# Causal mask of the maxima pass added by VectorE, and the maxima pass one unit behind the exp pass instead of three

### What does this kernel compute?

```python
q, k, v = proj(Wq), proj(Wk), proj(Wv)                 # (8, 16 heads, 512, 32)
scores = (q_r @ k_r.T + q_i @ k_i.T) / sqrt(16)
scores = where(tril(ones(512, 512)), scores, -inf)
probs = softmax(scores)
x = x + concat(probs @ v_r, probs @ v_i) @ Wo
x = x + _L0_xattn_ref(_layernorm(x), ctx, ctx)          # 16 x 16 scores for every token
x = x + _L0_ffn_ref(_layernorm(x), W, bias, a, b)
```

### Which lines change?

The mask matmul of the maxima pass is gone, and `scores` is split into `query_scores` (no mask) and `key_scores` (as before). VectorE takes each maximum by one `tensor_tensor_reduce` for each head and block: it adds the bf16 tile `causal` (zeros, with the triangle in its last 128 columns) to the scores, writes the sum back to the bank and keeps the maximum of the row. Ten operations a group over a whole bank, and two small ones that put the blocks' maxima together, become 16 operations of 128 to 512 columns. The maxima are no longer negated there; ScalarE negates them in its copy. `SHIFT` goes from 3 to 1, so that the last maximum of a group is taken at n = 0 and not n = 2; the transpose goes from n = 4 to 3, ScalarE's copy and the DMA from n = 5 to 3, and the products with the values start one unit later.

```diff
@@ -111,7 +111,7 @@
     SCALE = float(HD) ** -0.5
     assert D * G == P and D == 32 and NG == 4 and NT == 4 and CC == 2 and HD == 16 and T == 512
     UNITS = 10
-    SHIFT = 3
+    SHIFT = 1
     LN_PARTS = 2
     STACK_DMAS = 6
     PTR = 4
...
@@ -481,22 +480,27 @@
                             n += 1
                 last.then_inc(v_psum, 1)
-            def scores(bank, unit, lhs, rhs, slot, rows, key_side, done):
+            def query_scores(bank, unit, slot):
+
+                for h, blk, at, width in unit[0]:
+                    last = mm(bank[:, at:at + width], stack_q[0:STACK, slot, h, blk * P:(blk + 1) * P],
+                              stack_k[0:STACK, slot, h, 0:width], start=True, stop=True, skip_group_check=True)
+                last.then_inc(max_scored, 1)
+
+            def key_scores(bank, unit, slot):
                 parts, (col, count, step) = unit
                 for n, (h, blk, at, width) in enumerate(parts):
-                    first = blk * P if key_side else 0
-                    mm(bank[:, at:at + width], lhs[0:rows, slot, h, blk * P:(blk + 1) * P],
-                       rhs[0:rows, slot, h, first:first + width], start=(n == 0), stop=False,
+                    mm(bank[:, at:at + width], stack_k[0:STACK + 1, slot, h, blk * P:(blk + 1) * P],
+                       stack_q[0:STACK + 1, slot, h, blk * P:blk * P + width], start=(n == 0), stop=False,
                        skip_group_check=True)
-                mask = mask_k if key_side else mask_q
                 if count == 1:
-                    o, m = bank[:, col:col + P], mask[:, :]
+                    o, m = bank[:, col:col + P], mask_k[:, :]
                 else:
                     o = bank[:, :].rearrange("p (a n) -> p a n", n=P)[:, col // P:col // P + step // P + 1:step // P, :]
-                    m = mask[:, None, :].to_broadcast([P, 2, P])
-                mm(o, ident_b[:, :], m, start=False, stop=True, skip_group_check=True).then_inc(done, 1)
+                    m = mask_k[:, None, :].to_broadcast([P, 2, P])
+                mm(o, ident_b[:, :], m, start=False, stop=True, skip_group_check=True).then_inc(exp_scored, 1)
             def attend(units, slot, first_tile):
...
@@ -554,8 +558,7 @@
                         if st["C"]:
                             wait(pe, exp_done, n_exp_bank.up() - 2)
-                            scores(exp_bank[n % 2], KEY_UNITS[n], stack_k, stack_q, st["C"][1], STACK + 1,
-                                   True, exp_scored)
+                            key_scores(exp_bank[n % 2], KEY_UNITS[n], st["C"][1])
                         taken = max_unit(i, g, n)
                         if taken:
                             slot, unit = taken
...
@@ -563,30 +566,29 @@
                                 pe.wait_ge(stacked, n_stack.up(16 * STACK_DMAS))
                             wait(pe, max_taken, n_max_bank.up() - 2)
-                            scores(max_bank[unit % 2], QUERY_UNITS[unit], stack_q, stack_k, slot, STACK,
-                                   False, max_scored)
-                        if st["N"] and n == 0:
+                            query_scores(max_bank[unit % 2], QUERY_UNITS[unit], slot)
+                        if st["N"] and n == 1:
                             attend((8, 9), st["N"][1], first_tile - UNITS)
                         if st["C"]:
-                            if n == 2:
+                            if n == 3:
                                 if g % 2 == 0:
                                     pe.wait_ge(v_ready, n_v.up(2))
                                 wait(pe, acc_saved, n_acc.up() - 1)
-                            if n in (2, 4, 6, 8):
-                                attend((n - 2, n - 1), st["C"][1], first_tile)
+                            if n in (3, 5, 7, 9):
+                                attend((n - 3, n - 2), st["C"][1], first_tile)
                         if g == 1 and ok(i - 1) and n == 0:
                             output_projection(1)
                         if st["A"] and n in (1, 2):
                             if n == 1 and st["A"][1] == 0:
                                 pe.wait_ge(xt_ready, n_xt.up(CC))
                             project_qk(st["A"][1], n - 1)
-                        if st["M"] and n == 4:
-                            pe.wait_ge(max_ready, n_max_ready.up())
+                        if st["M"] and n == 3:
+                            pe.wait_ge(max_taken, n_max_ready.up(UNITS))
                             bank = take(0, max_row_ready, r_row)
                             nc.tensor.transpose(bank[0:G * NT, 0:P],
-                                                neg_max[:, st["M"][1] % 2, :, :].rearrange("p h t -> p (h t)"),
+                                                query_max[:, st["M"][1] % 2, :, :].rearrange("p h t -> p (h t)"),
                                                 ident[:, :]).then_inc(max_psum, 1)
                         if values_pair(i, g) and n in (0, 5):
                             project_v(values_pair(i, g)[1], n // 5)
...
@@ -675,7 +677,7 @@
                             src = late_scores if was_late(i, g) else head_probs[:, :, :]
                             nc.scalar.activation(head_probs[:, :, :], src, ACT.Exp,
                                                  scale=SCALE).then_inc(h_exp, 1)
-                        if st["N"] and n == 1:
+                        if st["N"] and n == 2:
                             act.wait_ge(pv_done, n_saved.up(UNITS))
                             wait(act, attn_ready, n_norm.up() - 1)
...
@@ -691,6 +693,15 @@
                         if g == 0 and ok(i - 3) and n in (2, 2 + 1):
                             layernorm(2, x2, x2n, n - 2)
+                        if st["M"] and n == 3:
+                            m_slot = st["M"][1]
+                            act.wait_ge(max_psum, n_row.up())
+                            wait(act, max_stacked, n_row_free.up(16) - 32)
+                            nc.scalar.activation(max_row[:, m_slot % 2, :], misc[0][0:G * NT, 0:P], ACT.Identity,
+                                                 scale=-1.0).then_inc(max_row_ready, 1)
+                            wait_apart(act, const_ready, (max_row_ready, n_row.now()))
+                            nc.scalar.dma_start(stack_q[STACK:STACK + 1, m_slot, :, :].bitcast(F32),
+                                                max_row[:, m_slot % 2, :].bitcast(F32)).then_inc(max_stacked, 16)
                         if st["N"] and n == 4:
                             act.wait_ge(acc_saved, n_norm.now())
                             if st["A"]:
...
@@ -708,14 +719,6 @@
                                 last = nc.scalar.activation(misc[1][half * 2 * D:(half + 1) * 2 * D, :], src, ACT.Exp,
                                                             scale=-1.0)
                             last.then_inc(inv_ready, 1)
-                        if st["M"] and n == 5:
-                            m_slot = st["M"][1]
-                            act.wait_ge(max_psum, n_row.up())
-                            wait(act, max_stacked, n_row_free.up(16) - 32)
-                            copy(max_row[:, m_slot % 2, :], misc[0][0:G * NT, 0:P]).then_inc(max_row_ready, 1)
-                            wait_apart(act, const_ready, (max_row_ready, n_row.now()))
-                            nc.scalar.dma_start(stack_q[STACK:STACK + 1, m_slot, :, :].bitcast(F32),
-                                                max_row[:, m_slot % 2, :].bitcast(F32)).then_inc(max_stacked, 16)
                         if values_pair(i, g) and n in (1, 5):
                             act.wait_ge(v_psum, n_v.up())
                             if n == 1:
...
@@ -822,16 +825,13 @@
             def take_max(n, ring):
-                dve.wait_ge(max_scored, n_scored.up())
+                wait_apart(dve, const_ready, (max_scored, n_scored.up()))
                 bank = max_bank[n % 2]
-                if n < G:
-                    o, v = neg_max[:, ring, n:n + 1, 3], bank[:, :]
-                elif n < 2 * G:
-                    o, v = seg_max[:, n - G, :], bank[:, :].rearrange("p (s k) -> p s k", k=P)
-                else:
-                    h = 2 * (n - 2 * G)
-                    o, v = neg_max[:, ring, h:h + 2, 1], bank[:, :].rearrange("p (s k) -> p s k", k=2 * P)
-                vec.tensor_reduce(o, v, axis=AX_X, op=ALU.max, negate=True).then_inc(max_taken, 1)
+                for h, blk, at, width in QUERY_UNITS[n][0]:
+                    v = bank[:, at:at + width]
+                    last = vec.tensor_tensor_reduce(v, v, causal[:, T - width:T], 1.0, -3.0e38, ALU.add, ALU.max,
+                                                    query_max[:, ring, h, blk:blk + 1])
+                last.then_inc(max_taken, 1)
             def sum_products(out, products, chunks):
...
@@ -880,11 +880,6 @@
                                 wait(dve, max_psum, n_row.up() - 2)
                             take_max(unit, ring)
```

(18 more changed lines are left out.)

### Where does the old version spend its time?

How to read it: one execution, slowest core, us unless ns; L and a number is a source line. 1 busy time by engine, 2 the same in 40 slices (tenths; PEclk the granted TensorE clock), 3 DMA queues, 4 the chain that set the end, 5 groups by cost and what they waited for, 6 DMA issues and landing times.

```text
span 917.0 us, 14890 instructions
## 1 busy us (share of the span) xinstructions
PE 708.1 (77%) x5099; PEld 469.6 (51%) x5099; DVE 659.5 (72%) x1200; ACT 394.0 (43%) x750; POOL 522.1 (57%) x434
## 2 busy tenths in 40 slices
PE   2679898988898988998898889888989897351023
PEld 2455555745565555565666556655665564140022
DVE  3544354436667876889678977897769777989983
ACT  3114455344534545545544554455444553510101
POOL 4000000033667685668766786678676876867972
PEclk9779999999999989999999999999999998775555
DMA  4786566556575557555655665566565600101000
GB/s 150 101 106 93 70 91 84 104 65 78 78 117 76 75 76 122 75 72 104 100 88 76 103 94 93 78 103 99 66 80 105 99 2 25 40 6 34 0 22 24
DMA packets 47927, 70.46 MB, mean 77 GB/s; under 512 B 4849, under 2 KB 22530, under 8 KB 47874
## 3 DMA queue, kind: packets, MB, share of 16 engines
q1 hardware_dynamic: 46850, 69.52, 49.7%
q10 hardware_dynamic: 1024, 0.26, 0.3%
HBM read 14.98 MB, written 4.19 MB: 21 GB/s over the span
## 4 chain that ended last, share of the span: by engine, by line
PE 45%; DVE 18%; DMA 18%; issue 9%; ACT 7%; POOL 2%; ACTq 0%; DVEq 0%; SPq 0%; POOLq 0%
PE misc L427 22%; DMA stack_q<-max_row 16%; PE acc_bank L427 7%; PE exp_bank L427 6%; PE max_bank L427 6%; DVE head_out L839 4%; DVE neg_max L834 2%; ACT probs L668 2%; PE sum_bank L427 2%; DVE head_scores L839 2%; DVE prod L314 2%; DVE k_lo L896 2%; POOL prod L1093 2%; ACT misc L708 2%; DMA stack_k<-k_lo 1%
## 5 line engine op out<-in xcount | busy, mean ns | idle before, releaser
L668 ACT ACTIVATE probs<-exp_bank 128x512 f32<-128x512 f32 x320 | 188.0, 592 | 242.3 <-PE exp_bank L427 238.8
L1093 POOL TENSOR_TENSOR prod<-head_probs,ctx_sb 128x256 f32<-128x256 f32 (+3 forms) x128 | 236.0, 1876 | 23.9 <-DVE head_out L839 21.9
L834 DVE TENSOR_REDUCE neg_max<-max_bank 128x1 f32<-128x512 f32 (+1 forms) x192 | 130.7, 685 | 95.1 <-PE max_bank L427 94.4
L427 PE MATMUL exp_bank<-stack_q,stack_k 97*128 97x384 f32 (+3 forms) x512 | 151.1, 358 | 38.8 <-DMA stack_q<-max_row 35.5
L314 POOL TENSOR_TENSOR prod<-x1n,ctx_sb 128x256 f32<-128x256 f32 (+2 forms) x112 | 174.9, 1594 | 6.3 <-ACT x1n L638 5.4
L427 PE MATMUL acc_bank<-probs,values 128*32 128x512 f32 (+3 forms) x1024 | 159.3, 452 | 18.2 <-ACT probs L668 14.5
L427 PE MATMUL max_bank<-stack_k,stack_q 96*128 96x384 f32 (+3 forms) x512 | 156.8, 368 | 5.1 <-DVE neg_max L834 4.1
L427 PE MATMUL sum_bank<-probs,ones 128*32 128x512 f32 (+3 forms) x1024 | 159.6, 454 | 0.0
L834 DVE TENSOR_REDUCE seg_max<-max_bank 128x4 f32<-128x512 f32 x128 | 87.1, 687 | 86.4 <-PE max_bank L427 85.2
L1026 POOL TENSOR_TENSOR ln_var<-ln_mv,eps 128x4 f32<-128x4 f32 x24 | 5.2, 218 | 220.6 <-DVE ln_mv L820 220.6
L427 PEld LDWEIGHTS exp_bank<-stack_q,stack_k 97*128 97x128 f32 x512 | 84.6, 195 | 65.1 <-DMA stack_q<-max_row 33.9
(11 more groups left out here) (115 smaller groups left out, 1240.0 us busy)
## 6 DMA issues: line engine op xcount, KB each, us to landing
stack_q<-q_hi SPq DMA_DIRECT2D x64, 256.0 KB, 5.4
stack_k<-k_hi SPq DMA_DIRECT2D x64, 256.0 KB, 8.1
stack_q<-q_lo SPq DMA_DIRECT2D x32, 256.0 KB, 6.6
stack_k<-k_lo SPq DMA_DIRECT2D x32, 256.0 KB, 9.6
x_in<-in_x SPq DMA_DIRECT2D x8, 512.0 KB, 3.5
ctx_sb<-in_ctx SPq DMA_DIRECT2D x32, 128.0 KB, 2.8
x<-in_x SPq DMA_DIRECT2D x8, 512.0 KB, 7.4
out<-y_sb SPq DMA_DIRECT2D x8, 512.0 KB, 3.2
```

Of the source, the lines that this page charges most:

```text
L427: return nc.tensor.matmul(*args, **kw)
L668: nc.scalar.activation(probs[:, (UNITS * g + n) % PTR, :], exp_bank[n % 2][:, :], ACT.Exp, scale=SCALE).then_inc(exp_done, 1)
L834: vec.tensor_reduce(o, v, axis=AX_X, op=ALU.max, negate=True).then_inc(max_taken, 1)
L1093: last = gp.tensor_tensor(pv_prod[:, COFF[j]:COFF[j + 1]].rearrange("p (q d k) -> p q d k", q=4, k=keys), head_probs[:, 4 * j:4 * j + 4, N ...
```

### What were the times without the change?

| what | value |
|---|---|
| time, median of 3 | 923.08 us (922.64 to 927.23) |
| the profiled execution: its time, its span | 918.79 us, 917.0 us |
| TensorE busy | 708.1 us (77%) |
| VectorE busy | 659.5 us (72%), 1200 instructions |
| GpSimd busy | 522.1 us (57%) |
| ScalarE busy | 394.0 us (43%) |
| mask matmuls of the maxima pass | 320, 85.6 us, 267 ns each |
| maxima, `neg_max<-max_bank` and `seg_max<-max_bank` | 192 and 128, 130.7 us and 87.1 us |
| TensorE busy from 760 to 917 us (the tail) | 51.54 us of 157 us |
| VectorE busy from 760 to 917 us | 129.54 us of 157 us |

### Did it help?

The kernel now needs 3.2% less time.

| kernel | time, median | ratio to the kernel before on the same chip (95% interval) |
|---|---|---|
| before | 922.86 us | |
| after | 892.68 us | 0.9675 (0.9601 to 0.975) |

The change makes the kernel about 30 us faster. The span of the profiled execution goes from 917.0 to 887.2 us, TensorE's busy time from 708.1 to 676.1 us, VectorE's from 659.5 to 677.5 us; GpSimd's stays at 522.1 us.

The account below looks back on a forecast made before the run. The prediction took TensorE to set the pace: at most 2.35 us a group to gain, less about 1.5 us taken back through VectorE, leaves 0.85 us a group, some 27 us, so 896 us (866 to 932 us).

Parts of the forecast that it names:

- The mask matmuls on TensorE: TensorE loses ten mask matmuls a group, each costing its columns, about 105 or 52 ns: 0.85 us a group.
- The wait for ScalarE's copy of the row: TensorE's wait for ScalarE's copy of the maxima row, 13.3 us in 400 us, should shrink: 0.75 us a group.
- The wait for the row's transfer: TensorE's wait for the DMA of the maxima row, 13.1 us in 400 us, should shrink: 0.75 us a group.
- VectorE's maxima: On VectorE, 16 operations with hand-outs of 0.07 to 0.15 us raise the maxima from 6.15 to 7.5 to 8.8 us.
- VectorE takes back about 1.5 us a group: VectorE becomes level with TensorE, which then waits for it: about 1.5 of the 2.35 us a group is lost.
- The tail: The part behind the 32 groups runs on GpSimd and VectorE and stays as it is.
- The slower side: Hand-outs of 0.2 us or more make VectorE set the pace, 23.5 us a group, 942 us; slower by over 0.5%: 0.22.

### Why was the prediction right in its time and wrong in its parts?

The prediction was 896 us (866 to 932 us), and 892.68 us was measured. Its sum was 2.35 us a group to be had, less 1.5 us taken back by VectorE, or 0.85 us a group and 27 us in all. It took TensorE for the engine that sets the pace. That mechanism was wrong, and the total holds by luck: the mask matmuls as saved time and one of the two waits were priced too high, VectorE's share taken back was too high as well, and the errors nearly made up for each other.

- **The main cause.** The gain is the schedule's: with `SHIFT`, the transpose, ScalarE's copy and send and the products with the values moved as in the change, and every mask matmul in place, the kernel took 896.25 us, about 28 of the 30 us. With the mask alone moved to VectorE it took 920.4 us. The schedule lets the row of maxima leave earlier. Before, ScalarE sent it behind exponentials that wait for VectorE's `k_lo`, and the next group could not start until it landed. Moving only that copy and send ahead of those exponentials in the old kernel gave 909.61 us; moving only the send two units later in the new one gave 933.69 us.
- **The mask matmuls on TensorE, 0.85 us a group, taken as saved time.** The size was about right: TensorE's busy time fell by 708.1 - 676.1 = 32 us, 1.0 us a group, and by 25 us against the new schedule with the matmuls in place (701.3 us). That it would shorten the kernel by as much was the step that failed. With the matmuls put back the new kernel took 897.36 us, 5 us more by the medians, where I had counted 27 us. TensorE was 90% busy, but a sequence was paced by the chain through the row's transfer, so the saved time became waiting. In the new schedule 20.5 us less busy time in 600 us came back as 20.3 us more waiting for the row, the maxima and ScalarE's exponentials. In the old one the wait for the row rose from 30.5 to 37.6 us, and the mean clock fell from 0.97 to 0.95.
- **The wait for ScalarE's copy of the row, 0.75 us a group, goes.** Right: 17.6 us in 600 us before, none after. Between the old kernel and the new schedule alone, in one sequence of equal work at full clock, this wait was 3.1 us of the 92.0 us before, and the sequence became 3.0 us shorter.
- **The wait for the row's transfer, 0.75 us a group, goes.** Wrong: 30.5 us before, 30.0 us after. The schedule alone brought it down to 23.9 us only, as the row left two units earlier but its flight grew from 7.9 to 9.5 us: it is now sent nearer to the beginning of a burst of 256 KB transfers and lands with the burst's end. The removed matmuls then gave 6 us back, as TensorE came to the start of the group earlier. With half of the columns left out of the stack transfers the flight was 3.4 us, the wait was gone wherever the half transfers ran, and the kernel took 868.24 us.
- **VectorE's maxima, 6.15 us a group to 7.5 to 8.8 us.** Too dear. Start to start the new operations take 0.61, 0.48, 0.25 and 0.36 us (512, 384, 128 and 256 columns), and four of each make 6.8 us. The 512 hand-outs, listed at 0.14 us each, overlap the next operation. VectorE's busy time rose by 18 us in all, 0.56 us a group.
- **VectorE takes back about 1.5 us a group.** Too much in this form. TensorE waited 11.5 us for the maxima in 600 us, and 0.9 us before, which is 0.4 us on each of some 27 groups. The giving back was real, but most of it was not VectorE's: of the 20.3 us of new waits above, 4.2 us are for the maxima, 6.3 us for the row and 9.8 us for ScalarE's exponentials.
- **The tail stays.** Right: the last exponential of the scores starts at 789.4 us of 917.0 us before and about 758 us of 887.2 us after, 128 and 129 us ahead of the end.
- **The slower side, a hand-out of 0.2 us or more and 942 us.** It did not come: the hand-out costs nothing between starts.

Left open: what moving the mask is worth to a few us. Three comparisons give 3.5 us (in the old schedule, clear of the noise), 4 and 5 us (in the new one, with intervals that overlap). Also open is how the schedule's gain divides beyond the 13 us of the earlier copy and send in the old kernel, and how much of the larger gains in the first sequences (8.0 and 4.7 us, where the old kernel's mean clock was 0.93 and 0.98, against 3.1 us at 1.00) is the clock's.

### What carries over to other kernels?

An engine that is 90% busy need not set the pace: follow the chain of waits around one period of the loop, and see whether the work that is taken away lies between its links. Look at what stands ahead of a small transfer that the next group waits for, on the queue of the engine that sends it and on the transfer engines; here a change of order alone was worth about 28 us, and 32 us less of matmuls about 5 us. Price a late landing at its wait plus what TensorE then does at the lower clock, and test a prediction's terms one by one, since a right total can hide several wrong ones.

### What did the runs show of the hardware?

- The read-out of an accumulated maximum, listed at 0.14 us, starts together with the next VectorE operation; the 512-wide fused operation took 0.61 us start to start, the plain one 0.60 us. The Trainium skill, "VectorE: DVE Perf Modes", section "Two Vector instructions with no wait between them", says that an operation that also writes out its accumulator is two instructions; this trace agrees, with 512 of each for 512 calls.
- An 8 KB transfer took 9.5 us (median) from issue to landing while the transfer engines were full with 256 KB transfers, 10.2 us when sent two units later, and 3.4 us (3.9 us at most) when those transfers were halved.
- After a stretch in which TensorE worked 0.01 us of 3 us, the next 3 us had a mean granted clock of 0.59, and twelve products took 2.56 us; they took 1.48 us behind a landing where TensorE had worked 3.83 us of the 5 us before it.
